# Turning tiles and spread columns on TensorE in one pass instead of multiplying by the identity or by ones

### Which function is being tuned?

```python
def _L0_gnn_ref(features, A, W1, b1, g1, be1, W2, b2, g2, be2):
    A_norm = A + jnp.eye(n, dtype=A.dtype)
    deg = jnp.sum(A_norm, axis=0) + jnp.sum(A_norm, axis=1) - jnp.diagonal(A_norm)
    dinv = jax.lax.rsqrt(deg)
    A_hat = A_norm * dinv[:, None] * dinv[None, :]
    agg = jnp.einsum('nm,bmd->bnd', A_hat, features)
    x = agg.reshape(-1, d)
    h = jax.nn.relu(_batchnorm(x @ W1.T + b1, g1, be1))
    out = _batchnorm(h @ W2.T + b2, g2, be2)
...
def _L1_gnn_ref(...):
    h = jax.nn.relu(jnp.einsum('ts,bsh->bth', adj, x @ Wg0 + bg0))
    h = jax.nn.relu(jnp.einsum('ts,bsh->bth', adj, h @ Wg1 + bg1))
    # then LSTMs over windows of 1 to 4 nodes
...
def _L2_gnn_ref(...):
    # 8 steps of
    f = alph * 0.5 * (adj_mx @ h - h) + h @ w_eff - h + x0
    h = h + dt * f
...
h = jnp.maximum(_layernorm(x, axis=-1), 0.0)
x = x + _L3_gnn_ref(h, adj, adj, L3_gnn_W1, L3_gnn_W2, L3_gnn_W3)
```

### Which lines change?

The diagonal tiles are gone. A column is read with step zero, as a tile of 128 equal columns, and turned against the identity. The products of H and X with the identity are marked as turnings; they still add to what is in the bank.

```diff
-            for t in range(NT):
-                nc.gpsimd.tensor_scalar(rowsum_diag[:, t], ident[:], rowsum[:, t:t + 1], None, ALU.mult).then_inc(s_loop, 1)
...
-            def alpha_diagonals(half):
-                for t in range(NT)[half * NT // 2:(half + 1) * NT // 2]:
-                    nc.gpsimd.tensor_scalar(alpha_diag[:, t], ident[:], alpha_half[:, t:t + 1], None, ALU.mult).then_inc(s_ad, 1)
...
-            alpha_diagonals(0)
-            beside = [((alpha_diagonals, 1),), ((first_bias,),), ((new_diagonal, 0), (new_diagonal, 1))]
+            beside = [((first_bias,),), ((new_diagonal, 0), (new_diagonal, 1))]
...
-            pool.wait_ge(s_p1, 2)
-            pool.wait_ge(s_agg, 2 * PAIRS - 1)
-            for t in range(NT):
-                last = nc.gpsimd.tensor_scalar(p1_diag[:, t], ident[:], p1[:, t:t + 1], None, ALU.mult)
-            last.then_inc(s_p1, 1)
...
-            pe.wait_ge(s_loop, 2 * NT)
-            for t in range(NT):
-                last = nc.tensor.matmul(bank[6][:, t * P:(t + 1) * P], ones[:], rowsum_diag[:, t], start=True, stop=True)
-            last.then_inc(s_bc, 1)
+            def to_all_rows(out, cols):
+
+                for t in range(NT):
+                    last = nc.tensor.transpose(out[:, t * P:(t + 1) * P], cols[:, t:t + 1].to_broadcast([P, P]), ident[:])
+                return last
+
+            pe.wait_ge(s_row, NT)
+            to_all_rows(bank[6], rowsum).then_inc(s_bc, 1)
             def alphas_to_all_rows():
-                pe.wait_ge(s_ad, NT)
-                for t in range(NT):
-                    last = nc.tensor.matmul(bank[ALPHA_BANK][:, t * P:(t + 1) * P], ones[:], alpha_diag[:, t], start=True, stop=True)
-                last.then_inc(s_aa, 1)
+                pe.wait_ge(s_P, 1)
+                to_all_rows(bank[ALPHA_BANK], alpha_half).then_inc(s_aa, 1)
...
-            pe.wait_ge(s_p1, 3)
-            for t in range(NT):
-                last = nc.tensor.matmul(bank[P1_BANK][:, t * P:(t + 1) * P], ones[:], p1_diag[:, t], start=True, stop=True)
-            last.then_inc(s_p1all, 1)
+            pe.wait_ge(s_p1, 2)
+            to_all_rows(bank[P1_BANK], p1).then_inc(s_p1all, 1)
...
                     last = nc.tensor.matmul(new_rows(s, t), H[:, s, t * P:(t + 1) * P], ident[:], start=False,
-                                            stop=(t + 1 == ts_of[h].stop), skip_group_check=True)
+                                            stop=(t + 1 == ts_of[h].stop), is_transpose=True, skip_group_check=True)
...
                     nc.tensor.matmul(bank[4 * s + FBANK[half]][:, place * P:(place + 1) * P], X[:, s, t], ident[:], start=(place == 0),
-                                     stop=False, skip_group_check=True)
+                                     stop=False, is_transpose=True, skip_group_check=True)
```

More of the change, by code:

```diff
@@ L128, in graph_stack_kernel @@
         Y2 = [nc.alloc_sbuf_tensor_at(f"normed2_{s}", [P, N], f32, offset=HN_at + 2 * s * 4 * N) for s in range(2)]
-        p1_diag = nc.alloc_sbuf_tensor_at("p1_diag", [P, NT, P], f32, offset=HN_at + 4 * N)
         p2_terms = nc.alloc_sbuf_tensor_at("p2_terms", [P, N], f32, offset=HN_at + 3 * 4 * N)
@@ L194, in graph_stack_kernel @@
         rowsum_diag = L0.take("rowsum_diag", [P, NT, P])
-        alpha_diag = L0.take("alpha_diag", [P, NT, P])
         L12 = Region(WTS.end)
@@ L264, in graph_stack_kernel @@
         s_w = sem("small_weights_loaded")
-        s_ad = sem("alpha_diagonals_ready")
         s_aa = sem("alpha_broadcast")
```

### What did one profiled run look like?

How to read it: one execution, slowest core, us unless ns; L and a number is a source line. 1 busy time by engine, 2 the same in 40 slices (tenths; PEclk the granted TensorE clock), 3 DMA queues, 4 the chain that set the end, 5 groups by cost and what they waited for, 6 DMA issues and landing times.

```text
span 289.0 us, 3963 instructions; the slowest of 8 cores (285.8 to 289.0 us)
## 1 busy us (share of the span) xinstructions
PE 277.1 (96%) x1362; PEld 224.7 (78%) x1362; DVE 199.0 (69%) x529; ACT 169.1 (58%) x335; POOL 126.6 (44%) x154
## 2 busy tenths in 40 slices
PE   7599999999999999999999999989999999999996
PEld 6588888888875446788878677778889898888896
DVE  1588898999588998684657566676799766523412
ACT  2476887799847999167248565756844125423330
POOL 1438799889741878717989100050008201000000
PEclk9999999999999999999999999999999999999999
DMA  6999000000150000000040000004000000000002
GB/s 102 316 335 329 24 0 3 0 1 0 41 215 1 0 0 0 3 0 2 0 145 0 0 2 0 0 3 128 0 2 0 0 2 0 0 2 0 0 0 75
DMA packets 4195, 12.53 MB, mean 43 GB/s; under 512 B 592, under 2 KB 2000, under 8 KB 3280
## 3 DMA queue, kind: packets, MB, share of 16 engines
q1 hardware_dynamic: 4032, 12.26, 13.3%
q10 hardware_dynamic: 144, 0.02, 0.1%
HBM read 11.76 MB, written 0.52 MB: 42 GB/s over the span
## 4 chain that ended last, share of the span: by engine, by line
PE 80%; DVE 9%; ACT 6%; issue 3%; DMA 1%; POOL 0%; DVEq 0%; ACTq 0%; POOLq 0%
PE bank L56 19%; PE bank L58 19%; PE bank L57 19%; PE bank L965 7%; PE bank L1370 3%; PE bank L1972 2%; PE bank L497 2%; DMA H<-adj_dram 1%; ACT bank L1413 1%; ACT lstm_gate_g L1413 1%; ACT lstm_tanh L1423 1%; DVE WqT_lo L1801 1%; PE bank L1328 1%; DVE bank L1473 1%; DVE lstm_h L1483 1%
## 5 line engine op out<-in xcount | busy, mean ns | idle before, releaser
L595 ACT ACTIVATE XN<-x_rest,shift,rstd 128x128 f32<-128x128 f32 x56 | 23.1, 487 | 4.4 <-DVE shift L680 4.4
L56 PE MATMUL bank<-AhT_hi,HN_hi 128*128 128x512 f32 x64 | 25.2, 394 | 0.3 <-DVE AhT_lo L714 0.3
L58 PE MATMUL bank<-AhT_hi,HN_lo 128*128 128x512 f32 x64 | 24.9, 390 | 0.0
L57 PE MATMUL bank<-AhT_lo,HN_hi 128*128 128x512 f32 x64 | 24.9, 389 | 0.0
L1029 ACT ACTIVATE Y<-H,bn_shift,bn_scale 128x512 f32<-128x512 f32 x32 | 23.1, 801 | 1.3 <-DVE bn_shift L1086 0.9
L965 PE MATMUL bank<-Y,W2T 128*128 128x512 f32 x48 | 21.5, 594 | 0.1
L626 ACT ACTIVATE H<-bank,vec 128x512 f32<-128x512 f32 x32 | 20.9, 682 | 0.8 <-PE bank L58 0.3
L400 POOL TENSOR_TENSOR HN_lo<-XN,HN_hi 128x512 fp32r<-128x512 f32 (+1 forms) x14 | 17.8, 1270 | 7.1 <-DVE HN_hi L734 7.1
L1413 ACT ACTIVATE bank<-bank,lstm_bias 128x256 f32<-128x256 f32 (+2 forms) x28 | 15.0, 537 | 9.1 <-PE bank L1370 7.7
L727 DVE BATCH_NORM_STATS2 st<-H 128x6 f32<-128x512 f32 x30 | 18.8, 678 | 0.2
L965 PEld LDWEIGHTS bank<-Y,W2T 128*128 128x128 f32 x48 | 9.0, 190 | 10.8 <-issue 7.4
(11 more groups left out here) (351 smaller groups left out, 854.2 us busy)
## 6 DMA issues: line engine op xcount, KB each, us to landing
x_rest<-x_dram SPq DMA_DIRECT2D x3, 1024.0 KB, 12.9
H<-adj_dram SPq DMA_DIRECT2D x4, 256.0 KB, 8.5
AT_raw<-adjT_dram SPq DMA_DIRECT2D x1, 1024.0 KB, 17.4
P_raw<-adj_dram SPq DMA_DIRECT2D x1, 1024.0 KB, 20.0
WihT<-L_WihT_dram SPq DMA_DIRECT2D x1, 1024.0 KB, 5.4
WqT_raw<-adjT_dram SPq DMA_DIRECT2D x1, 1024.0 KB, 4.8
WhhT<-L_WhhT_dram SPq DMA_DIRECT2D x1, 768.0 KB, 6.8
X<-x_dram SPq DMA_DIRECT2D x2, 256.0 KB, 7.3
```

The costliest lines, as they stand in the source:

```text
L56: nc.tensor.matmul(out, w[0], m[0], start=first, stop=False)
L57: nc.tensor.matmul(out, w[0], m[1], start=False, stop=False)
L58: return nc.tensor.matmul(out, w[1], m[0], start=False, stop=last)
L595: last = nc.scalar.activation(XN[s][:, t], xin(2 * q + s)[:, t], ACT.Relu, bias=shift[:, s, t:t + 1], scale=rstd[:, s, t:t + 1])
```

### What were the times without the change?

| what | before |
|---|---|
| time, median of 3 runs | 290.33 us |
| time of the profiled execution | 291.35 us |
| its span on the slowest core, core 7 | 289.0 us |
| TensorE (PE) busy, share of the span | 277.1 us, 96% |
| PE's share of the chain that ended last | 80% |
| VectorE (DVE), ScalarE (ACT), GpSimd (POOL) busy | 69%, 58%, 44% |
| row sums to all rows, line 533, in the chain | 8 passes, 0.89 us |
| alpha to all rows, line 538, in the chain | 8 passes, 0.89 us |
| H turned, line 1651, in the chain | 16 passes, 1.16 + 0.89 us |
| one diagonal tile on GpSimd | 0.60 us |

### What was predicted before the run?

TensorE was taken to run nearly without a gap where the change acts, savings counting only until its next wait: 0.9 + 0 + 0.2 + 0.55, about 1.65 us, giving 288.7 us, 8 times in 10 between 287.7 and 289.8.

### Faster or slower?

The edit cost 1.3% of the run time.

The changed kernel takes 294.29 us (293.71 to 294.57, 4 runs) against 290.29 us for the kernel before beside it: a ratio of 1.013, 95% interval 1.0106 to 1.0155. It is slower by 4 us, where 1.6 us of gain was forecast.

The account below looks back on a forecast made before the run.

Parts of the forecast that it names:

- Halving the passes: At row sums, alpha, p1, H and X: 128-column products take two passes, turnings one; 3.1 us of TensorE saved in all.
- The slow load: Twelve new turnings: step-zero weight loads four times 0.19 us, end near 294 us; slower by over 0.5% had chance 0.05.
- Row sums and alpha: Inside aggregations taken as gapless: 0.45 us of TensorE saved at each, counted in full, 0.9 us.
- p1, 0 us: Beside the batch norm: 0.45 us saved becomes wait, since the second-layer product's weight load already waits 0.92 us for ScalarE's Y.
- GpSimd's twelve diagonal tiles: GpSimd loses this work, but TensorE did not wait for it in these stretches, so nothing was counted.
- H and X, 0.2 and 0.55 us: First aggregation behind H and last product: 0.9 us saved at each, but low parts limit what counts to 0.2 and 0.55.

### Why was the prediction wrong?

The main cause of the slowdown is that four passes saved at p1 let GpSimd's subtraction for the transposed diffusion matrix start 0.45 us sooner against the batch norm, in front of two one-column operations on VectorE, which write the batch norm's shift and had been just ahead of it. Each went from 0.16 to 1.2 us, TensorE lost 2.1 us in wait, and on five of eight cores its clock was then at 1.2 GHz for 3.4 us, another 1.7 us. In the runs that show this the kernel before took 291.30 us. With p1 alone turned in one pass, and nothing else of the change, the kernel took 294.07 us, 0.9% more than that; with the whole change and the subtraction held until the shifts were done it took 290.96 us, no different from before. The second cause is that one entry fell out of GpSimd's list of side jobs (`beside` in the diff) with the diagonal tiles: 1.55 us. With the entry's place put back as an empty one the kernel took 291.91 us, and with both edits 289.51 us, 0.66% less than before.

Point by point:

- **Halving the passes** was right. A turning of 128 columns takes one pass where the product took two, and the row sums, alpha, p1, H and X each have half the matmul records.
- **The slow load**, named as the strongest way to a longer time, did not come: the load with step zero takes 136 ns, less than the 190 ns of the loads that it replaced. That the measured 294.29 us lies near the 294 us named for a slow load is chance.
- **Row sums and alpha, 0.9 us counted in full because the aggregations around them have no gap**: mis-sized. They bring 0.55 us. The aggregations were not gapless: behind the row sums TensorE's loads waited 0.32 us for GpSimd's low part before the change and 0.47 us after it, which takes back 0.15 us, and with the list's place put back there is one more such wait of 0.34 us, 35 us later, which takes back 0.2 us.
- **p1, 0 us, because the saving becomes wait**: right for TensorE, and the step that failed. The forecast looked only at who would wait for whom on that engine, and not at what its sooner end releases. With the subtraction held, the stretch from the last graph's batch statistics to the first turning of H takes 109.1 us, as before: the saving itself is indeed worth nothing. Released, the subtraction made it 111.2 us on three cores and 112.9 on five.
- **GpSimd's twelve diagonal tiles, nothing given**: the second failed step. Less work on GpSimd was taken as harmless because TensorE had not waited for it. But the jobs are tied to places between the low parts, and the diff removed a place: the scaling by alpha came before alpha was copied, GpSimd sat 2.70 us, and TensorE waited 1.47 us for the low part behind it.
- **H and X, 0.2 and 0.55 us, the rest of their savings ending in waits for low parts**: right in mechanism, too small for H. TensorE now waits 0.44 us for VectorE's low part at the first aggregation behind H and 0.15 us for the one of the last product. H brings about 0.35 us and X 0.5, and from the turning of H to the end all eight cores gain about 0.85 us against the 0.75 that was summed.

With both new losses taken out the traces show 1.4 us gained, where the sum said 1.65. The sum of the savings was nearly right, helped by two errors that offset each other (row sums and alpha short of their term, H above it); the two things that it left out were worth 3.6 us, and 1.7 us of clock on top: 3.9 us of loss in all, against the 4 us measured.

How VectorE and GpSimd block each other is told by the Trainium skill, page "SBUF — State Buffer", section "Who interferes with whom": a VectorE instruction with two inputs in SBUF contends with a GpSimd instruction that reads SBUF, the port pair that they share is "an exclusive lock", and "Issue order, not op shape, decides who blocks." The traces here agree: both shifts read two columns in SBUF, each ran 1.2 us, until about the end of one of GpSimd's subtractions of some 1.24 us, and 0.16 us without one beside it. By that rule the shift's own size is of no account, and a column costs what is left of the tile beside it.

### What carries over to other kernels?

When an engine gets done sooner, list what its end releases, and look at what runs at that moment on the engine that the released one can block; a small operation on the critical chain can take the length of a large one off it. When work is taken out of a hand-made interleave, keep its place or check each later job's waits again. A job that is off the critical path, such as the subtraction here, is best tied to the end of the critical chain itself and not to an event that happens to come after it.

### What did the runs show that was not expected?

- Two operations on one column of 128 values took 1.20 and 1.18 us beside GpSimd's subtraction, 7 times their 0.16 us. The kernel before cleared the same collision by 0.03 us: its last shift ended at 92.88 and the subtraction started at 92.91.
- After the same wait of 2.6 us the granted clock of TensorE fell to half for 3.4 us on five of eight cores and stayed at full on three; in the profiles of the kernel with p1 alone and of the one with the list's place put back it was five and three as well, but not the same cores. With a wait of 0.56 us in that place, with the subtraction held, it fell on none. What sets which cores it hits was not tried.
- A stationary load that reads one column with step zero takes 136 ns, against 140 ns for the load of a whole tile for a turning and 190 ns for the load of a whole tile for a product.
